# First-group prologue of a two-direction Mamba block: convolution split between VectorE and TensorE

### What is the reference?

```python
# h: (4, 1024, 128); INNER 256, 16 states, 4 taps, RANK 64; all float32
def mamba_dir(h, W_in, conv_w, conv_b, Wx, Wdt, bdt, A_log, D, W_out):
    x, z = split(h @ W_in.T)                       # 256 channels each
    x = silu(causal_conv(x, conv_w) + conv_b)      # 4 taps, per channel
    dt, Bm, Cm = split(x @ Wx.T)                   # 64, 16, 16
    dt = softplus(dt @ Wdt.T + bdt)
    dA = exp(dt[..., None] * -exp(A_log))
    dBx = (dt * x)[..., None] * Bm[:, :, None, :]
    # scan over tokens: s = dA_t * s + dBx_t ;  y_t = sum over states of s * C_t
    return ((y + x * D) * silu(z)) @ W_out.T
x = layernorm(h + mamba_dir(h, fwd...) + flip(mamba_dir(flip(h), rev...)))
# then: x = layernorm(x + ffn(x)); ffn: layernorm, clip by a global maximum, ternary weight product
```

### What was edited?

For the first group, channels 0 to 127 are projected by one matmul and convolved by VectorE with four operations on the result; channels 128 to 255 keep the convolution by matmuls. The scaled and transposed weights of the first half are made later, for the second group. Four first loads, and half of the transfers that spread dt and dt*x for slots 0 and 1, are issued by ScalarE; SyncE loads fewer things first and issues the spread of dt ahead of B and C. The transposes and copies of weights are split in two. The second half of dt*x moves from GpSimd to VectorE. The second group's Silu is made behind the first unit, straight from PSUM. A few constants put the token work of the first group two units later.

```diff
+FIRST_LATER_STAGES = {**LATER_STAGES, "copy x_dbl": 1}
...
+BC_ORDER = (0, 1, 2)
 TOKENS_TAKEN = (10, 0)
 TOKENS_SCALED = (((3, 2), (12, 13, 14, 15)), ((2, 3), (0, 1, 2, 3, 4)))
-FIRST_TOKENS_TAKEN = 1
-FIRST_TOKENS_SCALED = (((3,), (0, 1)), ((3,), (2, 3)))
+FIRST_TOKENS_TAKEN = 3
+FIRST_TOKENS_SCALED = (((3,), (2, 3)), ((3,), (4, 5)))
...
+        def replicate_step(eng, r, e):
+
+            k = BLOCK * (2 * (r % 2) + e)
+            rows = step[k:k + BLOCK, r // 2].rearrange("p c t -> p (c t)")
+            for j in range(FAR):
+                to = slice(BLOCK * NEAR * j, BLOCK * NEAR * (j + 1))
+                eng.dma_start(step_rep[to, r, e].rearrange("p c t -> p (c t)"),
+                              rows.unsqueeze(1).to_broadcast([BLOCK, NEAR, 2 * CHUNK])).then_inc(step_in[r], 16)
+
...
-            sp.dma_start(conv_w[:, FWD], conv_w_f.rearrange("(a p) k -> p a k", p=P)).then_inc(conv_in, 16)
+                sp.dma_start(wx_raw[0:32, g, :], wx[RANK:RANK + 32, :]).then_inc(loaded, 16)
+                sp.dma_start(wx_raw[32:64, g, :], wx[RANK:RANK + 32, :]).then_inc(loaded, 16)
+                sp.dma_start(wx_raw[64:128, g, :], wx[0:RANK, :]).then_inc(loaded, 16)
+                sp.dma_start(wdt_raw[:, g, :, RANK:], wdt.rearrange("(a p) r -> p a r", p=P)).then_inc(loaded, 16)
+
             w_in_quarters = w_in.rearrange("(q p) m -> p q m", p=P)
             sp.dma_start(w_in_raw[:, 0:DT, :], w_in_quarters[:, 0:DT, :]).then_inc(w_in_in, 16)
-            sp.dma_start(h_in[:, 0:TT, :], h_tiles[0][:, 0:TT, :]).then_inc(h_first_in, 16)
-            sp.dma_start(h_in[:, TT:2 * TT, :], h_tiles[0][:, TT:2 * TT, :]).then_inc(h_in_ready, 16)
-            per_channel(conv_b[:, FWD], conv_b_f).then_inc(conv_b_in, 16)
-            sp.dma_start(w_raw[:], w_ffn).then_inc(w_raw_in, 16)
-            load_step_weights(FWD)
-            sp.dma_start(w_out_raw, w_out).then_inc(weights_in, 16)
-            load_step_weights(REV)
-            sp.dma_start(w_in_raw[:, DT:2 * DT, :], w_in_quarters[:, DT:2 * DT, :]).then_inc(weights_in, 16)
+            load_step_weights(FWD, wx_in)
             for g in (FWD, REV):
                 _, _, _, _, bd, al, d = directions[g]
                 per_channel(bdt[:, g], bd).then_inc(dt_cols_in, 16)
                 sp.dma_start(a_log[:, g], al.rearrange("(a p) n -> p a n", p=P)).then_inc(dt_cols_in, 16)
                 per_channel(d_col[:, g], d).then_inc(dt_cols_in, 16)
+            sp.dma_start(w_raw[:], w_ffn).then_inc(w_raw_in, 16)
+            sp.dma_start(w_out_raw, w_out).then_inc(weights_in, 16)
+            load_step_weights(REV, weights_in)
+            sp.dma_start(w_in_raw[:, DT:2 * DT, :], w_in_quarters[:, DT:2 * DT, :]).then_inc(weights_in, 16)
...
-                for e in range(2):
-                    k = BLOCK * (2 * (r % 2) + e)
-                    rows = step[k:k + BLOCK, r // 2].rearrange("p c t -> p (c t)")
-                    for j in range(FAR):
-                        to = slice(BLOCK * NEAR * j, BLOCK * NEAR * (j + 1))
-                        sp.dma_start(step_rep[to, r, e].rearrange("p c t -> p (c t)"),
-                                     rows.unsqueeze(1).to_broadcast([BLOCK, NEAR, 2 * CHUNK])).then_inc(step_in[r], 16)
+                for e in range(1 if group == 0 and r < 2 else 2):
+                    replicate_step(sp, r, e)
...
             store_rows(0, 0)
-            load_bc(0, 0, 0)
             load_step(0, 0, 0)
+            load_bc(0, 0, BC_ORDER[0])
             load_step(0, 0, 1)
+            load_bc(0, 0, BC_ORDER[1])
             load_b_cols(0, 0)
-            for k in range(1, B_QUADS):
-                load_bc(0, 0, k)
+            load_bc(0, 0, BC_ORDER[2])
...
-            pool.wait_ge(u_taken, 2)
-            pool.wait_ge(xs_ready, 1)
-            nc.gpsimd.tensor_tensor(step[:, 1, 1, :], step[:, 1, 0, :], xs[:, 0, 1, :], ALU.mult).then_inc(dtx_ready, 1)
...
+            act.dma_start(h_in[:, 0:TT, :], h_tiles[0][:, 0:TT, :]).then_inc(h_first_in, 16)
+            act.dma_start(conv_w[:, FWD], conv_w_f.rearrange("(a p) k -> p a k", p=P)).then_inc(conv_in, 16)
+            act.dma_start(conv_b[:, FWD], conv_b_f.rearrange("(a p) -> p a", p=P), allow_slow_non_contiguous=True).then_inc(conv_b_in, 16)
+            act.dma_start(h_in[:, TT:2 * TT, :], h_tiles[0][:, TT:2 * TT, :]).then_inc(h_in_ready, 16)
             nc.scalar.preload_act_table_set(SILU)
...
+            def second_silu():
+
+                nc.scalar.preload_act_table_set(SILU)
+                act.wait_ge(conv_ps, 2)
+                nc.scalar.activation(xs[:, 1, 0, :], pre[:], ACT.Silu, bias=conv_b[:, FWD, 0:1]).then_inc(conv_sb, 2)
+                act.wait_ge(conv_ps, 3)
+                nc.scalar.activation(xs[:, 1, 1, :], c_ps[:, 0, :], ACT.Silu, bias=conv_b[:, FWD, 1:2]).then_inc(xs_ready, 1)
+                nc.scalar.preload_act_table_set(EXP)
...
+                        if first and s == 0 and n == 0:
+                            second_silu()
...
+            act.wait_ge(w_first_ps, 1)
+            nc.scalar.copy(w_first_t, c_ps[:, 1, 0:P]).then_inc(w_first_sb, 1)
             copy_ht(0, 0)
-            copy_w_conv(FWD, 0)
+            act.wait_ge(w_conv_ps, 1)
+            nc.scalar.copy(w_conv[:, FWD, :, P:2 * P], y_ps[:, 1, :].rearrange("p (k e) -> p k e", e=P)).then_inc(w_conv_sb, 1)
             act.wait_ge(conv_b_in, 16)
+            act.wait_ge(first_conv, 1)
+            nc.scalar.activation(xs[:, 0, 0, :], xs[:, 0, 0, :], ACT.Silu, bias=conv_b[:, FWD, 0:1]).then_inc(conv_sb, 1)
             act.wait_ge(conv_ps, 1)
-            nc.scalar.activation(xs[:, 0, 0, :], pre[:], ACT.Silu, bias=conv_b[:, FWD, 0:1]).then_inc(conv_sb, 1)
-            copy_ht(0, 1)
-            act.wait_ge(conv_ps, 2)
-            act.wait_ge(conv_sb, 1)
             nc.scalar.activation(xs[:, 0, 1, :], c_ps[:, 0, :], ACT.Silu, bias=conv_b[:, FWD, 1:2]).then_inc(xs_ready, 1)
             nc.scalar.preload_act_table_set(SOFTPLUS)
             act.wait_ge(dt_cols_in, 16 * 6)
             prepare(0, 0, "copy x_dbl")
+            copy_ht(0, 1)
             for a in range(DT):
                 act.wait_ge(u_ps, a + 1)
                 nc.scalar.activation(step[:, a, 0, :], c_ps[:, 1, :] if a else pre[:], ACT.Softplus,
                                      bias=bdt[:, FWD, a:a + 1]).then_inc(u_taken, 1)
+            act.wait_ge(first_dtx, 1)
+            replicate_step(act, 0, 1)
             nc.scalar.preload_act_table_set(EXP)
             act.wait_ge(a_log_ready, 1)
             nc.scalar.activation(neg_a[:], neg_a[:], ACT.Exp).then_inc(a_exp, 1)
-            prepare(0, 1, "take conv0")
-            prepare(0, 1, "silu")
-            nc.scalar.preload_act_table_set(EXP)
+            replicate_step(act, 1, 1)
...
-            scale_w_in(FWD)
-            dve.wait_ge(w_conv_ps, 2)
-            nc.vector.tensor_copy(w_conv[:, FWD, 2:4, :].rearrange("p k e -> p (k e)"), y_ps[:, 1, :]).then_inc(w_conv_sb, 1)
-
+            for a in (1, 0):
+                for k in range(TAPS):
+                    ins = scale_w_in(FWD, k, a)
+                ins.then_inc(scaled_ready, 1)
+
+            def copy_step_weights():
+
+                dve.wait_ge(weights_ps, 1)
+                nc.vector.tensor_copy(w_mix_t[:, 2:4, :].rearrange("p a m -> p (a m)"), da_ps[:, 2, 0:INNER]).then_inc(weights_sb, 1)
+                nc.vector.tensor_copy(wdt_t[:, FWD].rearrange("p a m -> p (a m)"), da_ps[:, 2, INNER:2 * INNER]).then_inc(weights_sb, 1)
+
+            def convolve_first():
+
+                x, y = pre[:], xs[:, 0, 0, :]
+                dve.wait_ge(x_first_ps, 1)
+                chained(nc.vector.tensor_scalar(y, x, conv_w[:, FWD, 0, PAD:TAPS], None, ALU.mult))
+                for k in range(PAD - 1, -1, -1):
+                    back = PAD - k
+                    ins = nc.vector.scalar_tensor_tensor(y[:, back:], x[:, 0:CHUNK - back], conv_w[:, FWD, 0, k:k + 1], y[:, back:],
+                                                         ALU.mult, ALU.add)
+                    if k:
+                        chained(ins)
+                ins.then_inc(first_conv, 1)
+
+            copy_step_weights()
+            convolve_first()
...
-                dve.wait_ge(weights_ps, 1)
-                nc.vector.tensor_copy(w_mix_t[:].rearrange("p a m -> p (a m)"), y_ps[:, 1, :]).then_inc(weights_sb, 1)
-                dve.wait_ge(weights_ps, 2)
-                nc.vector.tensor_copy(wdt_t[:].rearrange("p g a m -> p (g a m)"), da_ps[:, 2, :]).then_inc(weights_sb, 1)
+                dve.wait_ge(w_conv_ps, 2)
+                nc.vector.tensor_copy(w_conv[:, FWD, :, 0:P], y_ps[:, 0, :].rearrange("p (k e) -> p k e", e=P)).then_inc(w_conv_sb, 1)
                 dve.wait_ge(u_taken, 1)
                 dve.wait_ge(conv_sb, 1)
                 nc.vector.tensor_tensor(step[:, 0, 1, :], step[:, 0, 0, :], xs[:, 0, 0, :], ALU.mult).then_inc(first_dtx, 1)
-                dve.wait_ge(weights_ps, 3)
```

(149 more changed lines are left out.)

### Where does the old version spend its time?

How to read it: one execution, slowest core, us unless ns; L and a number is a source line. 1 busy time by engine, 2 the same in 40 slices (tenths; PEclk the granted TensorE clock), 3 DMA queues, 4 the chain that set the end, 5 groups by cost and what they waited for, 6 DMA issues and landing times. The chain is left out here.

```text
span 873.9 us, 9782 instructions
## 1 busy us (share of the span) xinstructions
PE 639.8 (73%) x2650; PEld 260.7 (30%) x2650; DVE 795.5 (91%) x816; ACT 653.4 (75%) x1147; POOL 794.5 (91%) x391
## 2 busy tenths in 40 slices
PE   8578785967769596877769686877769686657584
PEld 4233231423324132323324132323324132123223
DVE  2368999999989999999999999999999999999966
ACT  3577786877987786977888786977888786965614
POOL 0397999999998999999999999999999999999925
PEclk9869798979899897989989897989989898877778
DMA  3895655574685566485585556485574656476003
GB/s 66 170 197 97 145 110 113 109 169 89 145 172 105 116 119 145 83 173 115 123 180 106 128 113 141 88 162 131 121 169 85 138 102 142 99 161 197 28 0 97
DMA packets 82103, 108.11 MB, mean 124 GB/s; under 512 B 43649, under 2 KB 56961, under 8 KB 81793
## 3 DMA queue, kind: packets, MB, share of 16 engines
q1 hardware_dynamic: 82048, 107.49, 57.7%
HBM read 33.80 MB, written 6.55 MB: 46 GB/s over the span
## 5 line engine op out<-in xcount | busy, mean ns | idle before, releaser
L582 POOL TENSOR_TENSOR ring<-step_rep,bc_rep 128x1024 f32<-128x1024 f32 x192 | 452.0, 2374 | 14.3 <-DMA step_rep<-step 11.4
L836 ACT ACTIVATE da_ps<-step_rep,neg_a 128x512 f32<-128x512 f32 x384 | 257.3, 691 | 89.3 <-DVE ring L1102 88.8
L592 POOL TENSOR_TENSOR ch<-ring,bc_rep 128x1024 f32<-128x1024 f32 x120 | 284.3, 2371 | 12.8 <-DVE ring L1102 12.0
L1362 PE MATMUL y_ps<-ch,stack 128*32 128x512 f32 x1024 | 162.7, 711 | 105.1 <-POOL ch L592 70.4
L1102 DVE TENSOR_TENSOR_SCAN ring<-da_ps,ring 128x512 f32<-128x512 f32 x192 | 220.3, 1201 | 20.8 <-ACT da_ps L836 10.7
L1102 DVE TENSOR_TENSOR_SCAN ring<-da_ps,carry,ring 128x512 f32<-128x512 f32 x192 | 232.2, 1261 | 3.3 <-ACT da_ps L836 3.3
L761 ACT ACTIVATE dbx_tok<-c_ps,b_cols 128x256 f32<-128x256 f32 x256 | 111.2, 491 | 34.4 <-PE c_ps L1414 30.1
L1022 DVE TENSOR_TENSOR ch<-ring,c_ps 128x2048 f32<-128x2048 f32 x56 | 126.5, 2259 | 0.0
L1353 PE MATMUL c_ps<-x_dbl,select 128*128 128x512 f32 x160 | 101.0, 718 | 31.3 <-DVE ch L1022 23.7
L1301 PE MATMUL pre<-h_t,w_conv 128*128 128x512 f32 x248 | 113.8, 601 | 3.8 <-ACT xs L713 2.7
L1426 PE MATMUL da_ps<-ident,dbx_tok 128*128 128x128 f32 x512 | 76.1, 283 | 26.4 <-DVE ring L1102 25.1
(11 more groups left out here) (188 smaller groups left out, 606.8 us busy)
## 6 DMA issues: line engine op xcount, KB each, us to landing
step_rep<-step SPq DMA_DIRECT2D x256, 256.0 KB, 5.4
bc_rep<-bc_rows SPq DMA_DIRECT2D x96, 256.0 KB, 5.0
h_res<-in_L_attn_hidden_states SPq DMA_DIRECT2D x4, 512.0 KB, 6.3
x_rows<-xn SPq DMA_DIRECT2D x7, 256.0 KB, 5.8
h_in<-in_L_attn_hidden_states SPq DMA_DIRECT2D x3, 512.0 KB, 6.9
xn_rows<-xhat SPq DMA_DIRECT2D x6, 256.0 KB, 2.0
bc_rep<-x_rows SPq DMA_DIRECT2D x1, 1536.0 KB, 9.3
step_rep<-xn_rows SPq DMA_DIRECT2D x1, 1536.0 KB, 6.6
```

Of the source, the lines that this page charges most:

```text
L582: nc.gpsimd.tensor_tensor(ring[:, i % RING], dtx_rep[:, r], b_rep[:, s % 2, k, :].unsqueeze(1).to_broadcast([P, 2, CHUNK]), ALU.mult).then ...
L592: nc.gpsimd.tensor_tensor(ch[:, n % CH_RING], ring[:, unit(b, s, n) % RING], c_rep[:, s % 2, k, :].unsqueeze(1).to_broadcast([P, 2, CHUNK] ...
L836: nc.scalar.activation(bank, dt_rep[:, r, e, :], ACT.Exp, scale=neg_a[:, half_of(unit), 2 * (unit % 2) + e, g, k:k + 1]).then_inc(da_ready, 1)
L1362: ins = nc.tensor.matmul(y_ps[column_block(m, e), half_of(m), :], stack[:], ch[:, m % CH_RING, e, :], start=False, stop=place_of(m) == STA ...
```

### How long did it take before?

| what | value |
|---|---|
| three runs | 875.75, 877.95, 879.01 us; median 877.95 us |
| profiled execution, span | 873.9 us |
| PE, DVE, ACT, POOL busy | 73%, 91%, 75%, 91% of the span |
| GpSimd busy in 0 to 20 us, 20 to 40 us | 1.49 us, 5.86 us |
| DMA engines' mean busy share in 0 to 20, 20 to 40, 40 to 60 us | 0.33, 0.69, 0.89 |

### What did the forecast say?

GpSimd, busy without a gap in the loop, and VectorE almost so, were taken as the bound, so an earlier loop start shortens the end. Start and transfer gains less ScalarE's costs: 8 us net, 870.0 us, range 865.0 to 875.0 us.

### Faster or slower?

The kernel now needs 0.55% more time.

The changed kernel takes 882.10 us (median of 13 runs, 880.49 to 887.22) against 878.12 us before: ratio 1.0055, 95% interval 1.0038 to 1.0073. By the medians it is 4.0 us slower; 870.0 us was forecast. The profiled execution has a span of 880.4 us, 873.9 us before: 6.5 us apart, as the profiled run of the kernel before was a short one (875.75 us).

What follows compares the result with a forecast made beforehand.

Steps and rivals of the forecast that it cites:

- A microsecond at the start of the loop is one at the end: Serial chain ahead of the loop: each microsecond of earlier loop start shortens the end equally, unless the first group takes it back.
- Convolution on VectorE: Ahead of the loop: 0.9 us matmul, four VectorE passes, some 3.3 us with waits; last Silu at about 12 us, 5 us won.
- GpSimd's first product: Start of the loop: shared issuing of spreads, B and C behind the first slot, bring it from 33.44 to about 26 us.
- The third product: First group: its transfer now goes ahead of the four slow b_cols ones; it waited until 42.95 us, up to 10 us won.
- Second Silu and its tables: First units of the loop: second Silu with two table loads takes about 4 us of ScalarE, counted against the win.
- The way to the other side: First group: burdened ScalarE delays exponentials and turned tokens, win and 3 us more lost, 881 us; slower by over 0.5%: 0.07.
- The sum: Whole kernel: gains ahead of the loop and in transfers, less ScalarE's Silu, table loads and issuing, counted as 8 us net.

### Why was the prediction wrong?

The forecast was 870.0 us, with 0.76 for a kernel faster by over 0.5%. The kernel takes 882.1 us and is 0.55% slower.

**Main cause.** The change also put the token work of the first group two units later, by three constants: the unit at which TensorE transposes the second half, and the units at which ScalarE scales each half. The forecast gave these no term. They cost 12.4 us in the changed kernel: with only these three constants put back it took 869.7 us (11.8 us, if each of the two is first set against the kernel before on its own chip). In the old kernel with nothing but these constants changed they cost 8.5 us (886.0 against 877.6 us). Two steps of order are behind it. First, TensorE's transpose of the second token half fell behind an addition that waits for a product of GpSimd; ScalarE waited 8.3 us for the transpose, and the exponentials of unit 5 stood behind that wait. Moving the transpose alone to unit 2, ahead of the addition, brought 875.1 us, 7.0 us less (6.5 us against the kernel before on the same chip). Second, the last four scalings fell behind the next group's Softplus and its two table loads; with these moved ahead of it as well the kernel took 868.4 us. That was 7.8 us less than the kernel before on its chip, where the transpose alone had brought 2.5 us: 5.3 us for this step, and 4.5 us by the profiled spans. In the Trainium skill, Perfetto Trace Analysis, under Tensor Engine Instruction (MATMUL, LD_WEIGHTS), ScalarE, VectorE and GpSimd are called strict FIFO, and TensorE's reordering is called limited, weight loads pulled ahead of matmuls; the trace agrees: the exponentials of unit 5 start at 56.37 us, right behind the scaling that had waited until 54.91.

Point by point:

- *A microsecond at the start of the loop is one at the end, if nothing in the first group takes it back.* The first part held roughly: at unit 8 of the first group the changed kernel's scan starts 4.1 us later than before, and its median is 4.0 us longer. The match is partly luck, as the two profiled executions end 6.5 us apart. With the constants put back the scan of unit 8 starts 5.5 us earlier than before, the profiled span is 6.2 us shorter and the median 7.9 us. The condition is where the forecast failed: it was stated and then not examined for the token constants, which stood in the diff.
- *Convolution on VectorE, some 3.3 us beside the other half on TensorE.* Right: four passes from 10.07 to 13.17 us. The last Silu was put at 12 us and starts at 13.90, as the projection ends only at 10.04 us, and the convolution of the other half on TensorE, which stands behind it, at 13.47 us. TensorE had waited 1.16 us for the Wdt transfer ahead of it, and the projection took 1.65 us, not 0.9. The granted clock reads 1.00 there, the 2.4 GHz level, and at 15.07 us two matmuls of the same shape take 1.02 us. The change had also cut the warm-up matmuls from ten to six, but no run put them back, so what slowed the projection stays open. So 3.0 us were won up to the dt*x product, not 5.
- *GpSimd's first product from 33.44 to about 26 us.* Wrong: 32.63 us. From the dt*x product to it lie 13.9 us, against 11.6 us before. The transfers of slot 0, of B and C, and of slot 1 run side by side, while SyncE's second transfer of B and C took 3.7 us to issue. B and C, which the change puts behind the first spreads, were what the product waited for last; ScalarE's exponentials of the spread dt start at 29.47 us already. With all spreads issued by SyncE and the old token constants the product came at 30.62 us, and the kernel took 869.8 us against 869.7 with two engines issuing (0.9928 and 0.9914 of the kernel before, not resolved). In the Trainium skill, DMA: Bandwidth & Descriptors, under Issuing engines are not separate DMA queues, transfers of all issuing engines interleave on the same 16 DMA engines, and issuing from several saves only issue time; the traces agree: in the two stretches from 24 to 32 us the DMA engines moved 236 and 244 GB/s with two engines issuing, 222 and 234 with one.
- *The third product up to 10 us earlier, as its transfer goes ahead of the four slow b_cols transfers.* Right in kind, 5 us in size: 37.9 and not 42.95 us. This is the lead of 5.4 us that the scans have at unit 4.
- *Second Silu and its tables, about 4 us, against the win.* The kernel before had the Silu and two table loads too, between 27.86 and 34.14 us, ahead of its first exponentials, so this was work moved and not added. The place cost nothing that could be seen: put ahead of the first unit it gave 881.2 us, and GpSimd's first product at 32.1 us against 32.6.
- *The way to the other side: ScalarE overloaded, 881 us.* Near in time, half right in mechanism. In the first step ScalarE was not overloaded; it stood idle for 8.3 us because of the order of TensorE's work. The second step is of the kind that was feared: at unit 5 the Softplus and its table loads, 59.51 to 63.16 us, stood ahead of four scalings, and VectorE waited 6.60 us for the turned tokens of unit 6. The first exponentials were not late: they start at 29.47 us, at 34.16 before.
- *The sum, 8 us net.* For everything but the token constants it came out: 7.9 us, ratio 0.9914 (0.9863 to 0.9966). The terms did not: 7.4 us were forecast up to GpSimd's first product and 0.6 us came, and up to 10 us at the third, where 5 came. How 8 us was made of them was not said, so the equal sum is luck as far as the runs show.

Left open: how the 7.9 us divide between the convolution, the order of the transfers and the rest. Only the issuing by two engines was taken away alone, and it was worth nothing that shows. The trace with the constants put back points to GpSimd: the scans lead by 2.2 us at unit 5 and by 5.6 us at unit 6, where a product by C comes 4.7 us earlier than before and with it the addition ahead of unit 6's tokens.

### What carries over to other kernels?

Where engines take their work in program order, a moved constant is a moved place in every stream that reads it: look at what now stands just ahead of the moved operation on each engine, and when that is ready. A diff's small constants deserve a term each in the sum; here three of them, at 12.4 us, outweighed the 7.9 us of a rebuilt start. To date a loss, list one repeating operation's starts in both traces and find the step at which the difference turns.

### What did the runs show of the hardware?

A transfer took longer to issue while the DMA engines were busy: with two engines issuing, SyncE's first two bc_rep issues took 5.35 us together and ScalarE's third spread 3.81 us, where such a pair took 1.23 us before, at 23.18 us with the DMA engines almost idle. One engine alone also shows it, in a smaller size: with SyncE issuing everything, that pair took 2.65 us. Busy time by stretch, after, for these microseconds (the last three columns are TensorE's granted clock, the DMA engines' share and GB/s):

```profile
24.00:28.00 4.00, 4.00 (x11) 1.74 (x10) 3.33 (x15) 0.00 (x0) 0.00 (x0) 1.00 0.97 236
28.00:32.00 4.00, 0.79 (x5) 0.36 (x3) 0.00 (x0) 2.52 (x3) 0.00 (x0) 1.00 1.03 244
```

The DMA engines are busy throughout (shares 0.97 and 1.03), at 236 to 244 GB/s; with SyncE alone issuing they moved 222 to 234 GB/s in the same stretches.

A transfer issued from ScalarE takes its place in ScalarE's stream: four first loads moved its first table load from 0.71 to 2.86 us, and two spreads, issued from 19.49 us on, held another until 21.88 us, though the Softplus ahead of it had ended at 19.60.

A switch of ScalarE's tables cost 1.3 us in this stream: exponentials end at 30.77 us, the load runs from 30.78 for 1.28 us, the Silu starts at 32.08. In the Trainium skill, ScalarE: Activation LUTs, under What ACT_TABLE_LOAD costs, the load is the same, about 1.28 us, with a drain of 1.38 us beside it for 2.66 us in all; no such drain shows here, and the measurement decides.
